# Attention and expert block: a column-form load of x, the routed rows' norm ahead of the line terms, row duplicates on ScalarE

## The edit

- x is given a second time, transposed per batch, and loaded straight into xT, which now has two buffers. TensorE's transposes of x and VectorE's copy of them are gone. ScalarE's queue issues one more load for each batch, and each half of the points' projection waits for the copy of the feature transposes that used its PSUM bank.
- The norm of the routed rows of batch b-2 (`norm_out`) stands ahead of the line terms of batch b+1 on VectorE, where it stood behind the sum of squares.
- The copy of the split rows to their duplicate is made by ScalarE (`copy_rows`), and GpSimd's scatter waits for it.
- Two filler matmuls in place of four stand ahead of the feature transposes (`stay_busy`).
- 18 units of the shared expert stand ahead of the rounds in place of 20; the other two stand behind the rounds.
- In the third phase the stores are issued by SyncE's queue, each behind the refill of the batch four later, in place of ScalarE's queue.

```diff
...
-def block_program(nc, x, bo, rb, w_attention, w_experts, out):
+def block_program(nc, x, x_cols, bo, rb, w_attention, w_experts, out):
     NB = x.shape[0]
...
         place_i = sb("place_i", [P, 2, NT], I32)
-        EARLY = 20
+        EARLY = 18
+        LATE = 2
         SLOTS = 16
         MID_SLOT = EARLY // 2 % (SLOTS // 2)
+        LATE_SLOT = (EARLY // 2 + 1) % (SLOTS // 2)
         xT_sh = sb("xT_sh", [P, SLOTS // 2, 2, T], FP16)
...
         x_in = sb_a("x_in", [P, 2, NT, P])
-        xT = sb_a("xT", [P, T + 1])
+        xT = sb_a("xT", [P, 2, T + 1])
         p12 = sb_a("p12", [P, 2, 2, NT, H, 4])
...
         w_in = sem("w_in"); signs_done = sem("signs_done"); bo_full = sem("bo_full"); bo_read = sem("bo_read")
-        xT_full = sem("xT_full"); xT_read = sem("xT_read")
+        xT_in = [sem("xT_in0"), sem("xT_in1")]
         pts_full = sem("pts_full"); pts_read = sem("pts_read"); val_full = sem("val_full"); val_read = sem("val_read")
...
         dve_step = sem("dve_step"); pool_step = sem("pool_step")
-        xres_done = sem("xres_done"); parted = sem("parted"); pad_done = sem("pad_done"); split_done = sem("split_done")
+        xres_done = sem("xres_done"); parted = sem("parted"); pad_done = sem("pad_done"); split_done = sem("split_done"); rows_copied = sem("rows_copied")
         x1T_full = sem("x1T_full"); x1T_read = sem("x1T_read"); x1T_out = [sem("x1T_out0"), sem("x1T_out1")]
...
                 pool.wait_ge(rows_ready, c + 1)
+                pool.wait_ge(rows_copied, c + 1)
                 pool.sem_inc(parted, 1)
...
+        def late_at(j):
+            return EARLY + ROUND * ROUNDS + j
+
...
             round_of(ROUNDS - 1)
-        assert NSH == EARLY + MIDS * ROUNDS and NRT == NRING * ROUNDS and NRING == 2 * TURN and ROUND == 14
+        assert NSH == EARLY + MIDS * ROUNDS + LATE and NRT == NRING * ROUNDS and NRING == 2 * TURN and ROUND == 14
...
             over_rounds(sp, routed, shared)
+            sp.wait_ge(acc_done, EARLY)
+            load_shared(NB - 1, LATE_SLOT)
             for q in range(NRING):
...
                 load_z(b + ZRING, r)
-            with sp.Fori(0, NB // ZRING - 1) as i:
+            def store(b, r):
+                sp.wait_ge(res_done, b + 1)
+                sp.dma_start(out[bass.ds(b, 1)].rearrange("a (t p) d -> p (a t) d", p=P), res[:, r // 2, NT * (r % 2):NT * (r % 2 + 1)])\
+                    .then_inc(res_out[r], 16)
+
+            for r in range(ZRING):
+                refill(r, r)
+            with sp.Fori(1, NB // ZRING - 1) as i:
                 for r in range(ZRING):
                     refill(ZRING * i + r, r)
+                    store(ZRING * (i - 1) + r, r)
+            for b in range(NB - 2 * ZRING, NB):
+                store(b, b % ZRING)
             for k in range(4):
...
             pool.memset(minus_half[:, :], -0.5).then_inc(consts, 1)
-            pool.memset(xT[:, 0:1], 0.0).then_inc(consts, 1)
+            pool.memset(xT[:, :, 0:1], 0.0).then_inc(consts, 1)
             pool.memset(feat[:, :, :], 0.0).then_inc(consts, 1)
...
-            def transpose_x(c, par):
-                pe.wait_ge(xin_in[par], 16 * (c // 2 + 1) if isinstance(c, int) else 16 * ((c - par) // 2 + 1))
-                for t in range(NT):
-                    mm = pe.transpose(W0[:, t * P:(t + 1) * P], x_in[:, par, t, :], ident[:, :])
-                mm.then_inc(xT_full, 1)
-
-            def project_points(c, half):
+            def loads_of(c, par):
+                return 16 * (c // 2 + 1) if isinstance(c, int) else 16 * ((c - par) // 2 + 1)
+
+            def project_points(c, par, half):
...
                 if half == 0:
-                    pe.wait_ge(xT_read, c + 1)
+                    pe.wait_ge(xT_in[par], loads_of(c, par))
+                if not (isinstance(c, int) and c == 0):
+                    pe.wait_ge(featT_read, HP * c - 1 + half)
                 for j in range(2):
                     t = 2 * half + j
-                    pe.matmul(w[:, 2 * j * P:2 * (j + 1) * P], xT[:, 1 + t * P:1 + (t + 1) * P], w_allT[:, 0:2 * P],
+                    pe.matmul(w[:, 2 * j * P:2 * (j + 1) * P], xT[:, par, 1 + t * P:1 + (t + 1) * P], w_allT[:, 0:2 * P],
                               start=True, stop=False, skip_group_check=True)
                     mm = pe.matmul(w[:, 2 * j * P:2 * (j + 1) * P].rearrange("p (a n) -> p a n", a=2)[:, :, 0:H * 4],
-                                   xT[:, t * P:(t + 1) * P], w_prevT.rearrange("p (a n) -> p a n", a=2),
+                                   xT[:, par, t * P:(t + 1) * P], w_prevT.rearrange("p (a n) -> p a n", a=2),
                                    start=False, stop=True, skip_group_check=True)
...
-            def project_values(c):
+            def project_values(c, par):
                 pe.wait_ge(pts_read, 2 * (c + 1))
                 for t in range(NT):
-                    mm = pe.matmul(W0[:, t * P:(t + 1) * P], xT[:, 1 + t * P:1 + (t + 1) * P], w_allT[:, 2 * P:3 * P],
+                    mm = pe.matmul(W0[:, t * P:(t + 1) * P], xT[:, par, 1 + t * P:1 + (t + 1) * P], w_allT[:, 2 * P:3 * P],
                                    start=True, stop=True)
...
-            transpose_x(0, 0)
             pe.wait_ge(signs_done, 3)
-            project_points(0, 0)
-            project_points(0, 1)
-            project_values(0)
+            project_points(0, 0, 0)
+            project_points(0, 0, 1)
+            project_values(0, 0)
             pe.wait_ge(bv_spread, 1)
...
                 transpose_feat(0, g)
-            pe.wait_ge(featT_read, HP)
-            transpose_x(1, 1)
...
                 if not last:
-                    project_points(b + 1, 0)
+                    project_points(b + 1, 1 - par, 0)
                 logits(0, 1)
                 if not last:
-                    project_points(b + 1, 1)
+                    project_points(b + 1, 1 - par, 1)
                 logits(0, 2)
...
                 if not last:
-                    project_values(b + 1)
+                    project_values(b + 1, 1 - par)
                 logits(1, 0)
...
                 if not last:
-                    stay_busy(b, par, 2, 4)
+                    stay_busy(b, par, 2, 2)
                     if first:
...
                 logits(3, 4)
-                if ahead(b):
-                    pe.wait_ge(featT_read, HP * (b + 2))
-                    transpose_x(b + 2, par)
             over_batches(pe, body)
...
             turn["before"] = turn["now"]
-            for p in (ROUND - 2, ROUND - 1):
-                down_at(ROUNDS - 1, p)
+            pe.wait_ge(sh_in[LATE_SLOT], 32 * (1 + len(range(LATE_SLOT, EARLY // 2, SLOTS // 2))))
+            for j in range(LATE):
+                gate_up(late_at(j), j, columns_of(LATE_SLOT, j), SHARED)
+                down_at(ROUNDS - 1, ROUND - 2 + j)
+            for j in range(LATE):
+                wait_emptied(ROUNDS - 1, ROUND - 2 + j)
+                down(late_at(j), j, SHARED)
...
+            def copy_rows(c, par):
+                act.wait_ge(split_done, c + 1)
+                act.copy(xrow[:, par, :, 1, 0:P], xrow[:, par, :, 0, 0:P]).then_inc(rows_copied, 1)
+
...
+            def load_columns(c, par):
+                if not (isinstance(c, int) and c < 2):
+                    act.wait_ge(val_full, c - 1)
+                act.dma_start(xT[:, par, 1:T + 1], x_cols[bass.ds(c, 1)].rearrange("a p n -> p (a n)"))\
+                    .then_inc(xT_in[par], 16)
+
             def load_x(c, par):
-                act.wait_ge(xres_done, c - 1) if not (isinstance(c, int) and c < 2) else None
+                if not (isinstance(c, int) and c < 2):
+                    act.wait_ge(xres_done, c - 1)
                 act.dma_start(x_in[:, par], x[bass.ds(c, 1)].rearrange("a (t p) d -> p (a t) d", p=P))\
...
+            load_columns(0, 0)
+            load_columns(1, 1)
             load_x(0, 0)
...
                 if ahead(b):
+                    load_columns(b + 2, par)
                     load_x(b + 2, par)
...
                 exps(b, 2, (1, 2, 3))
+                if routes(b):
+                    copy_rows(b - 2, par)
                 copy_out(b, 1)
...
             copy_x1T(NB - 2, 0)
+            copy_rows(NB - 2, 0)
...
             early(6)
+            copy_rows(NB - 1, 1)
             tanh_logits(NB - 1)
...
             over_rounds(act, unit, unit)
-            high_half(unit_at(ROUNDS - 1, ROUND - 1), ROUND - 1)
-            for p in range(ROUND - 3, ROUND - 1):
-                send(ROUNDS - 1, p)
+            for j in range(LATE):
+                gate(late_at(j), j)
+                high_half(late_at(j) - 1, 1 - j)
+                send(ROUNDS - 1, ROUND - 3 + j)
+            high_half(late_at(LATE - 1), LATE - 1)
...
                     ins.then_inc(res_done, 1)
-                    act.wait_ge(res_done, b + 1)
-                    act.dma_start(out[bass.ds(b, 1)].rearrange("a (t p) d -> p (a t) d", p=P), res[:, r, NT * h:NT * (h + 1)])\
```

(29 more changed lines are left out.)

## The program it belongs to

```python
# attention: x_prev is x shifted by one token
q1, q2 = [x, x_prev] @ W1_q.T, [x, x_prev] @ W2_q.T       # (16, 512, 16 heads, 4)
k1, k2 = x @ W1_k.T, x @ W2_k.T
q = plucker(q1, q2); k = plucker(k1, k2)                   # six products of pairs, normalised to length 1
attn = softmax(causal(q @ (k @ J6.T).T * 6 ** -0.5))
o = (attn @ (x @ Wv.T + bv)) @ Wo.T + bo
x1 = layernorm(x + o)
# mixture of experts
probs = sigmoid(x1 @ Wr.T + rb); scores, idx = top_k(probs, 2)
ffn = expert_s(x1) + sum_e cw[e] * expert_e(x1)            # expert(x) = (silu(x @ Wg.T) * (x @ Wu.T)) @ Wd.T
out = layernorm(x1 + ffn)
```

## The kernel as it stood

| what | value |
|---|---|
| median of 3 runs | 1033.42 us |
| profiled execution, own time / span | 1028.26 us / 1026.1 us |
| mean granted TensorE clock | 0.897 |
| busy share of the span: TensorE / VectorE / GpSimd / ScalarE | 76% / 66% / 61% / 57% |
| chain that ended last, by engine | PE 51%, DVE 15%, issue 15%, ACT 9%, POOL 5% |
| VectorE copy of PSUM to xT (L1221), one | 0.69 us |
| VectorE copy of the row duplicates (L1323), one | 0.51 us |
| VectorE norm of the routed rows (L1310), four in a batch together | 1.18 us |
| ScalarE copy of 128x512 fp32 (L1043), one | 584 ns |
| ScalarE waits for scores in the stretch 100 to 580 us | 68.8 us |

### Its profile

How to read it: one execution, slowest core, us unless ns; L and a number is a source line. 1 busy time by engine, 2 the same in 40 slices (tenths; PEclk the granted TensorE clock), 3 DMA queues, 4 the chain that set the end, 5 groups by cost and what they waited for, 6 DMA issues and landing times.

```text
span 1026.1 us, 24733 instructions
## 1 busy us (share of the span) xinstructions
PE 780.4 (76%) x7726; PEld 496.6 (48%) x7727; DVE 674.9 (66%) x1755; ACT 588.9 (57%) x907; POOL 621.8 (61%) x907
## 2 busy tenths in 40 slices
PE   2688988889888988898898776978786868777300
PEld 2434544444444444444453355756565656665300
DVE  5647787888888888888885557644444444454294
ACT  1378867777777777777776623444443434444245
POOL 6346657877787778777876653044444444444584
PEclk8699999999999999999998889898888888899655
DMA  5000001110111011101110722421313131312195
GB/s 179 11 12 11 22 16 49 40 41 26 51 41 41 21 51 41 41 21 51 41 33 27 217 74 67 105 58 57 88 57 86 55 82 53 87 55 59 53 282 167
DMA packets 87757, 66.01 MB, mean 64 GB/s; under 512 B 8292, under 2 KB 78182, under 8 KB 87696
## 3 DMA queue, kind: packets, MB, share of 16 engines
q1 hardware_dynamic: 62032, 39.77, 13.7%
q0 software_dynamic: 8768, 17.07, 5.1%
q10 hardware_dynamic: 16896, 8.39, 2.8%
HBM read 34.50 MB, written 31.74 MB: 65 GB/s over the span
## 4 chain that ended last, share of the span: by engine, by line
PE 51%; DVE 15%; issue 15%; ACT 9%; POOL 5%; another core or an unknown queue 2%; DMA 2%; ACTq 1%; SPq 0%; DVEq 0%; POOLq 0%
PE S L885 13%; PE O L706 12%; PE O L901 6%; PE S L691 6%; PE W L641 4%; ACT probs L1036 3%; POOL probs L526 2%; DVE hid L1561 2%; PE W L665 2%; PE W L731 2%; ACT hid L1151 2%; PE W L643 2%; ACT res L1179 2%; PE W L916 1%
## 5 line engine op out<-in xcount | busy, mean ns | idle before, releaser
L1036 ACT ACTIVATE probs<-S 128x1024 f32<-128x1024 f32 x320 | 322.6, 1033 | 99.9 <-PE S L691 76.5
L526 POOL TENSOR_SCALAR_AFFINE_SELECT probs<-probs 128x256 f32<-128x256 f32 (+1 forms) x448 | 232.9, 547 | 127.0 <-ACT probs L1036 126.1
L598 POOL DMA_INDIRECT z_scratch<-y,rows x144 | 142.8, 992 | 186.6 <-ACT y L1124 144.9
L1561 DVE TENSOR_TENSOR hid<-hid 128x512 f16<-128x512 f32 x104 | 71.9, 692 | 165.2 <-ACT hid L1151 137.7
L706 PE MATMUL O<-probs,v_aug 128*32 128x512 f32 (+3 forms) x2048 | 171.2, 454 | 12.3 <-POOL probs L526 12.3
L1132 ACT ACTIVATE silu<-S 128x512 f32<-128x512 f32 x104 | 62.2, 598 | 195.0 <-PE S L885 153.0
L691 PE MATMUL S<-qkT 32*128 32x512 f16 (+3 forms) x1024 | 137.1, 308 | 31.9 <-PE S L691 17.7
L256 POOL DMA_INDIRECT rows_scratch<-xrow,slot_i x128 | 128.6, 1005 | 48.2 <-issue 27.8
L901 PE MATMUL O<-w_T,hid 128*128 (+1 forms) x1248 | 108.2, 240 | 60.3 <-DVE hid L1561 49.6
L885 PE MATMUL S<-xT_rt,w_T 128*128 128x256 f16 x864 | 125.2, 301 | 19.1 <-issue 13.4
L901 PEld LDWEIGHTS O<-w_T,hid 128*128 128x128 f16 x1248 | 90.0, 108 | 81.9 <-issue 65.0
(11 more groups left out here) (151 smaller groups left out, 1167.7 us busy)
## 6 DMA issues: line engine op xcount, KB each, us to landing
rows<-rows_scratch SPq DMA_DIRECT2D x72, 130.0 KB, 2.2
z<-z_scratch SPq DMA_DIRECT2D x32, 256.0 KB, 4.4
x_in<-in_L_attn_x ACTq DMA_DIRECT2D x16, 256.0 KB, 2.9
x_scratch<-x SPq DMA_DIRECT2D x16, 256.0 KB, 2.3
x1T_scratch<-x1T SPq DMA_DIRECT2D x16, 256.0 KB, 2.0
xT_sh<-x1T_scratch SPq DMA_DIRECT2D x16, 256.0 KB, 6.0
x_in<-x_scratch SPq DMA_DIRECT2D x16, 256.0 KB, 6.6
out<-res ACTq DMA_DIRECT2D x16, 256.0 KB, 2.7
```

The source lines that it names most:

```text
L526: pool.affine_select(out=v, in_=v, compare_op=ALU.is_ge, fill=0.0, base=0, pattern=[[0, v.shape[1]], [1, P]], channel_multiplier=-1).then_ ...
L598: pool.indirect_dma_start(out=z_dram, in_=y[:, q, a, :], in_offset=None, out_offset=bass.IndirectOffsetOnAxis(ap=rows[:, q, a, P + 1:P + 2 ...
L1036: act.activation(probs[:, g % 2, c, :], S[(g + c) % 2][:, :], ACT.Exp, scale=-SCALE / SPLIT_UP ** 2).then_inc(s_exp, 1)
L1561: dve.tensor_tensor(hid16[:, par, 1, :], hid[:, par, :], hid16[:, par, 0, :], ALU.subtract)\
```

## Forecast, written ahead of the run

TensorE was taken to set the first phase's pace, VectorE close behind, and ScalarE's steps to lie on the third phase's chain. Savings 13.5 + 1 + 3.5 + 5.5 = 23.5 us gave 1010 us, range 999 to 1022.

## Measured

Faster: a run takes 1.8% less time than it did.

The changed kernel takes 1016.27 us, the median of 10 runs (1006.04 to 1020.89), against 1033.41 us before (1029.24 to 1043.46, 10 runs). The ratio is 0.9817, with a 95% interval of 0.9773 to 0.9860: 17.1 us less. The profiled execution took 1018.86 us with a span of 1016.9 us.

The account below looks back on a forecast made before the run.

Parts of the forecast that it names:

- The term of the first phase: First phase, TensorE pacing with VectorE close behind: net 0.9 us a batch over 15 batches, 13.5 us saved.
- 1.2 us between the scores and the projection: First phase, TensorE: without x's transpose, its copy and the waits, the projection can start about 1.2 us earlier each batch.
- a discount: First phase: half of the gain taken back for ScalarE's added copy and issue, leaving net 0.9 us a batch.
- the norm would fill part of VectorE's wait for the points: First phase, VectorE: the norm, 1.18 us, moves to where it can fill part of the wait for the points.
- ScalarE's added work: First phase, each batch: a copy of about 0.55 us and an issue of about 0.4 us; half the gain taken back.
- The 3.5 us of the late units: Two early units, about 2.0 us apart, move behind the rounds, where GpSimd still scatters: net 3.5 us saved.
- The 5.5 us of the third phase: Third phase: store issue off ScalarE's queue saves about 0.4 us a batch over 14 batches, 5.5 us.
- the step that was to fall to 2.1 us a batch: Third phase: ScalarE's chain step, every 2.48 us, can fall to what VectorE allows, some 2.1 us.
- The 1 us at the start: Start of the kernel: 1 us saved, besides the 13.5 us over 15 batches.

## Afterwards

### Why the direction and the size were nearly right, and which steps were not

**The main cause of the 17.1 us.** It is the second load of x in column form. Alone in the kernel before, it took 21.9 us off (1013.58 against 1035.44 us); its ratio, 0.9817, is that of the whole change. The norm put ahead of the line terms works against it: alone in the kernel before it cost 18.9 us (1054.37 against 1035.44 us), and the changed kernel with the norm put back took 993.56 us, 0.9617 of the kernel before, where the changed kernel is at 0.9782 on one chip and 0.9817 on another. The other four parts are not small together: with them, the column load and the norm in its old place, 38.0 us came off (993.56 against 1031.59 us), 16 us more than with the column load alone. The traces give the stores of the third phase 3.6 us of this and the late units some 4 us. The values of the last batch came 4.4 us earlier than with the column load alone (502.4 against 506.8 us), with the copy of the row duplicates on ScalarE and two fillers fewer. Another 8.0 us lie in the expert rounds (309.4 against 317.4 us), which vary as much between kernels with the same code there, so what brought them stays open.

**The term of the first phase, 13.5 us, was right in its cause and wrong in its make-up.** The prediction took 1.2 us between the scores and the projection as won in every batch, and after a discount spread 0.9 us evenly over 15 batches. The saving at a full clock was there: 32.6 us a batch where before had 33.95, and 1.0 us less between the scores and the projection. But 12 us were won in three early batches and 8.5 us were lost in the ten loop batches. Even the column load alone won nothing in the loop: its ten batches took 34.15 us in the mean, and 14.8 of the 16.0 us by which its last values came earlier were there at the values of batch 4. In the early bodies TensorE had waited longer than in the steady batch that was read, as the timeline of the kernel before shows:

```profile
100.24 0.66 PE L631 MATMUL W<-ident,x_in 128*128 128x128 f32 x4 [1.49 <-DVE qkT L1274]
...
101.68 0.63 PE L641 MATMUL W<-w_allT,xT 128*128 128x256 f32 x1 [0.47 <-DVE xT L1221]
```

That is 1.5 us of wait, the transpose and 0.5 us more, and the granted clock fell to one half behind it, at 101.9 us, and again at 136.0 us behind the same wait of the next batch. Batches of 33.1 and 34.5 us, each with a fall, became 28.7 and 29.5 us at full clock in the changed kernel (28.7 and 30.1 us with the column load alone):

```profile
78.39:111.45 33.06, 30.28 (x286) 15.95 (x284) 22.27 (x51) 25.40 (x31) 19.13 (x36) 0.95 0.03 9
111.45:145.91 34.46, 31.47 (x311) 16.80 (x309) 28.48 (x78) 26.43 (x33) 20.14 (x37) 0.95 0.08 24
```

```profile
73.32:102.02 28.70, 27.45 (x280) 14.35 (x278) 23.55 (x54) 25.14 (x30) 19.54 (x37) 1.00 0.10 29
102.02:131.47 29.45, 28.54 (x305) 15.28 (x303) 26.28 (x67) 26.45 (x33) 19.21 (x38) 1.00 0.09 28
```

**The step that failed: the norm would fill part of VectorE's wait for the points.** It did fill it, and more. The wait was far shorter than the norm: 3.8 us of idle time ahead of the line terms over nine batches between 200 and 500 us, so 0.4 us a batch, for a norm of 1.2 us. The idle time went to nothing, but for that the norm ran into the time when the points were ready. And its operations took longer in the new place. VectorE's groups between 200 and 500 us, before and changed (columns: count, busy us, mean ns of one, idle before):

```profile
L1227 DVE TENSOR_TENSOR prodA<-p 128x192 f32<-128x192 f32 (+2 forms) x54 | 27.1, 586 | 3.8 <-ACT p L1021 3.8
L1310 DVE TENSOR_SCALAR x<-ysum,meanvar,rstd 128x128 f32<-128x128 f32 x36 | 10.3, 347 | 1.0 <-DVE nrm L1238 0.8
```

```profile
L1255 DVE TENSOR_TENSOR prodA<-p 128x192 f32<-128x192 f32 (+2 forms) x54 | 28.3, 611 | 0.0
L1338 DVE TENSOR_SCALAR x<-ysum,meanvar,rstd 128x128 f32<-128x128 f32 x34 | 14.6, 489 | 0.3
```

The norm's mean went from 347 to 489 ns. In the old place GpSimd was issuing the scatters of rows beside it. In the new place it runs masks or its own line products: in the batch shown GpSimd starts the products at 304.38 us, between the norm's start at 303.55 and its end at 305.10:

```profile
304.38 3.23 POOL L532 TENSOR_TENSOR prodB<-p 128x192 f32<-128x192 f32 x6 [0.20 <-ACT p L1037]
```

Between 200 and 500 us, operations of the norm mainly beside products took 512 ns in the mean, those mainly beside masks 435 ns. The Trainium skill (Trainium Architecture — The Big Picture, section What this means for kernel authors) says that among the engines only VectorE and GpSimd contend for on-chip memory, through a shared port pair that one locks against the other; the 489 ns agree in direction, but no run here separates that from other causes.

What followed mattered more. Slots, the subtraction of the terms and the first normalised outputs stand in line behind the line terms, and TensorE's second output transpose waits for them: 1.3 to 1.6 us in place of 0.7 us, 1.65 us with the norm moved alone, and 0.7 us again with the norm put back. Idle time on VectorE looked free in the rows, but the end of its sequence was what TensorE waited for. The prediction read the wait ahead of the line terms and not the one 6 us later.

**The clock was left out of the sum.** The prediction has no term for it, and counted each wait of TensorE at its own length. Between 150 and 535 us the granted clock fell to one half twice before the change, nine times in the changed kernel and seven times when it was profiled on another chip. A loop batch of the changed kernel took 32.6 to 33.4 us without a fall and 34.4 to 37.4 us with one or two. With the norm back, eight falls remained, but a batch with a single short one took only 33.0 to 33.6 us, and the clock was at one half for 24 us of the loop in place of 37.5 us. Four filler matmuls in place of two left seven falls and a ratio of 0.9773, within the intervals of the changed kernel's: the cut filler isn't the main cause. With the column load alone there were eight. Both the column load and the longer wait thus go with more falls. The wait moved alone into the kernel before gave nine in place of two, and six of the nine in the changed kernel stand right behind it. For the column load it stays open why the clock falls behind a 1.3 to 1.4 us pause inside the scores that the kernel before has as well, and passed mostly at full clock.

**ScalarE's added work, for which half of the gain was taken back.** The copy of the duplicates took 0.67 us in the batch read and the second issue 0.36 us, close to the 0.55 and 0.4 us assumed. With the norm in its old place, the shortest batches took 32.3 us with this copy on ScalarE and two fillers, and 32.5 us with the copy on VectorE and four fillers. So no cost of it can be seen in a batch at full clock, though the copy was never moved by itself. That the discount for it came close to what the norm and the clock took away was luck.

**The 3.5 us of the late units** are near what the traces show, but not confirmed: ahead of the rounds five kernels with 18 early units took 4.7 us less in the mean than four with 20, and nothing was lost behind in the mean, where single profiles differ by 10.6 us. The timed run points the other way if anywhere: with the two units back in front the kernel took 0.9727 of the kernel before, against 0.9782 and 0.9817 for the changed one on other chips, with intervals that overlap.

**The 5.5 us of the third phase were too high, and came from another place.** With the stores on ScalarE's queue the phase took 55.9 to 56.6 us in four kernels, with SyncE's 52.4 to 53.3 us in five, so 3.6 us less. ScalarE left the chain as said, from 38% to 8% of it with its store issue. But the step that was to fall to 2.1 us a batch fell only from 2.49 to 2.42 us in the mean over the twelve batches in the middle, as VectorE's two passes, GpSimd's sums and the loads took over. That is 0.9 us; the last two batches gave 1.7 us and the way to the end of the second batch 0.8 us.

**The 1 us at the start** was not there at the first batch's values (15.9 before, 16.0 us after), but 2.6 us were won by the second's.

The outcome, 1016 us against a forecast of 1010, came so near in part by luck, as the errors have opposite signs: more was won in the early batches than counted, and the norm and the clock took some of it away again.

### What to carry to other kernels

Before an operation is moved into an engine's idle time, follow what stands behind it in that engine's order to the next place where another engine waits: idle time ahead of a step is no slack if the end of the sequence is being waited for. Compare the length of that idle time with the length of what is moved into it, too: here it was 0.4 us for 1.2 us. Read the first bodies of a pipelined loop as well as a steady one, as the largest waits may stand there. Where TensorE's waits come with falls of the granted clock, price a wait by batches with and without a fall, and test parts of a bundled change alone, since one part can hide the loss of another: without the norm's move this change took 38 us off (993.56 against 1031.59 us on one chip) instead of 17 to 23.

### What the runs showed of the hardware

- Between 150 and 535 us the granted clock fell for about 3.5 or 7 us at a time, and the same wait does not always bring it: in the changed kernel a wait of 1.28 us ahead of the output transpose passed at a granted clock of 1.00 (batch of 32.6 us), one of 1.30 us behind the loop, at 518.5 us, had a fall right behind it.
- The same VectorE operation, 128x128 fp32, took 347 ns in the mean in one place of the program, beside GpSimd's scatters, and 489 ns in another, beside GpSimd's masks (435 ns) and products (512 ns).
- The phases repeat unequally well: five profiles of kernels with the same code for the expert rounds spread over 10.6 us there (309.4 to 320.0 us), but over 1 us or less in the third phase for each way of storing. What makes the rounds vary stays open.
